# Self attention turned from stages into one pipeline over token tiles, with the softmax division moved behind the product with the values

## The diff under test

All blocks between cross attention and the first feed-forward head become one block. Its engines go through 14 steps; in a step, each works on several tiles at different points of their way. Nine uses of a PSUM bank per step share four banks in turn, and TensorE waits before each use until the one four places earlier has been read. Scores stay in four other banks. The bias is multiplied in by TensorE (as two fp32r parts against stacked identities) and no longer added by VectorE. Keys are spread by ScalarE over two heads instead of eight, with products of 32 rows. The weights are turned undivided; 16 more small products per tile with a block of ones give the sums in the output's layout, and VectorE takes the reciprocal there and multiplies. Inverse roots come from Ln and Exp with a Newton step, per tile for the second norm. Rows of the third layer are turned, split and put into gate logits within the same steps; the first two heads' weights are split early. Loads are issued beside the work.

```diff
-def norm_finish(nc, stats, mv, rstd, sem, tag):       # Sqrt on ScalarE, reciprocal on VectorE
-    ...
-def self_attention(nc, d, s, sb, ps, sem):            # the blocks shown above
+def self_attention(d, s, sb, sem):
...
+    def uses_in(step):
+        kinds = [("X", step), ("O", step - 3), ("QK", step), ("Y", step - 3), ("V", step - 2), ("X2", step - 4), ("L", step - 5),
+                 ("T0", step - 2), ("T1", step - 2)]
+        return [(kind, n) for kind, n in kinds if has(n)]
+    order = [use for step in range(STEPS) for use in uses_in(step)]
...
+    def bank(use):
+        return s["late_ps"][:, 4 + place[use] % 4, :]
...
+    def norm_of(v, n, mv, ve, rstd, newt, steps, base, log):
+        v.wait_ge(log, n)
+        v.scalar_tensor_tensor(out=newt, in0=ve, scalar=1.0, in1=rstd, op0=ALU.mult, op1=ALU.mult).then_inc(steps, 1)
+        ...                                            # three more small operations
...
+    def act_program(act, beside):
...
+        for step in range(STEPS):
+            if has(step - 3):                          # T0, T1: turned weights out of PSUM
...
+            if has(step):                              # X, then qs, then the keys of two heads
...
+            if has(step - 1):
+                n = step - 1
+                act.wait_ge(e_step, 2 * n + 2)
+                e = E[:, n % 2, :, :].rearrange("p h k -> p (h k)")
+                act.activation(e, e, ACT.Exp).then_inc(p_ready, 1)
+            if has(step - 2):                          # V into the block-diagonal VB, two copies
...
+            if has(step - 4):                          # X2 into xs2, then its high part xH
...
+            if has(step - 5):                          # Exp of the gate logits
...
+            if has(step - 3):
+                n = step - 3
+                act.wait_ge(n2, 7 * n + 3)
+                act.activation(rstd2[:, n:n + 1], ve2[:, n:n + 1], ACT.Ln).then_inc(n2_log, 1)
+                act.wait_ge(n2_log, 2 * n + 1)
+                act.activation(rstd2[:, n:n + 1], rstd2[:, n:n + 1], ACT.Exp, scale=-0.5).then_inc(n2_log, 1)
+            beside(step)
...
+        def softmax(n):
+            scores = psA.rearrange("p s (h k) -> p s h k", k=TQ)
+            v.wait_ge(s_full, n + 1)
+            v.tensor_reduce(mx.rearrange("p (s h) -> p s h", s=4), scores, AX.X, ALU.max).then_inc(e_step, 1)
...
+            v.tensor_tensor(E[:, n % 2, :, :].rearrange("p (s h) k -> p s h k", s=4), scores,
+                            mx.rearrange("p (s h) -> p s h", s=4).unsqueeze(3).to_broadcast([P, 4, 4, TQ]), ALU.subtract).then_inc(e_step, 1)
+
+        def normed(n):
+            full(v, ("O", n))
+            v.reciprocal(oR[:, :], bank(("O", n))[:, DM:2 * DM]).then_inc(r_step, 1)
...
+            v.tensor_tensor(oT[:, n % 2, :, :].rearrange("p m q -> p (m q)"), bank(("O", n))[:, 0:DM], oR[:, :], ALU.mult).then_inc(o_out, 1)
...
+        for step in range(STEPS):
+            if has(step - 3):
+                normed(step - 3)
+            if has(step - 1):
+                softmax(step - 1)
+            if has(step - 3):
+                output(step - 3)                       # residual, bn_stats, bn_aggr, + EPS
+            if has(step - 3):
+                n = step - 3
+                norm_of(v, 2 * n + 2, mv2, ve2[:, n:n + 1], rstd2[:, n:n + 1], newt[:, n:n + 1], n2, 7 * n + 3, n2_log)
...
+    def pe_program(pe):
+        def use(kind, n):
+            i = place[(kind, n)]
+            o = bank((kind, n))
+            if i >= 4:
+                pe.wait_ge(*bank_read(i - 4))
...
+            elif kind == "O":
+                pe.wait_ge(t_out, 2 * n + 2)
+                pe.wait_ge(v_out, 2 * n + 2)
...
+                        for x, rows in ((0, VB[:, n % 2, b, p, :]), (DM, ones[:, :])):
+                            mm = pe.matmul(o[row0:row0 + 2 * DK, x + c:x + c + TQ], rows,
+                                           pT[:, n % 2, 2 * (p % 4) + p // 4, b * TQ:b * TQ + TQ], start=True, stop=True,
+                                           skip_group_check=True)
...
+        def scores(n):
...
+            for strip in range(4):
+                pe.matmul(psA[:, strip, :], ident2R[:, :], alibiR[:, strip * DM:strip * DM + DM], start=True, stop=False,
+                          skip_group_check=True)
+            for m in range(KT):
+                for strip in range(4):
+                    rows = slice(32 * strip, 32 * strip + 32)
                     for b in range(2):
...
+                        mm = pe.matmul(psA[tok_rows(b), strip, m * P:m * P + P], qs[rows, r, m, b * TQ:b * TQ + TQ],
+                                       kbd[rows, r, m, b, :, :].rearrange("p h k -> p (h k)"), start=False, stop=True,
+                                       skip_group_check=True)
+            mm.then_inc(s_full, 1)
+        for step in range(STEPS):
+            begun = False
+            for kind, n in uses_in(step):
+                if kind != "X" and not begun and has(step - 1):
+                    scores(step - 1)
+                begun = begun or kind != "X"
+                use(kind, n)
```

More of the change, by code:

```diff
@@ L60, in constants @@
     alibi = slopes[None, :, None] * dist[:, None, :]
-    alibi = np.where((dist <= 0)[:, None, :], alibi, np.float32(-1e30)).reshape(TQ, H * TQ)
+    alibi = np.where((dist <= 0)[:, None, :], alibi, np.float32(-1e30))
+    alibi = alibi[:, [8 * m + 2 * strip + i for strip in range(4) for m in range(2) for i in range(2)], :].reshape(TQ, H * TQ)
     return {
@@ L69, in constants @@
         "c_alibi": np.concatenate([alibi, alibi]).astype(np.float32),
+        "c_ident2": (part[:, None] % TQ == part[None, :] % TQ).astype(np.float32),
+        "c_parity": (part[:, None] // DK % 2 == np.arange(2)[None, :]).astype(np.float32),
     }
@@ L758, in _ @@
                     pe_use(pe, use)
-def norm_finish(nc, stats, mv, rstd, sem, tag):
[L763 to L778, removed]
@@ L781, in known @@
 def known(i, least):
     return not isinstance(i, int) or i >= least
-def self_attention(nc, d, s, sb, ps, sem):
[L792 to L862, removed]
-                for k in range(KT):
[L864 to L870, removed]
@@ new lines, in self_attention, with part_of, has, bank_read @@
+def self_attention(d, s, sb, sem):
+    x1, x2, ident, psA = s["x1"], s["x2"], s["ident"], s["late_ps"][:, 0:4, 0:DM]
+    PAIRS, STEPS = H // 2, NT + 6
+    shared = s["f_pT"].rearrange("p h n q -> p (h n q)")
+    taken = [0]
+    def part_of(size):
+        taken[0] += size
+        assert taken[0] <= FH * NT * P
+        return shared[:, taken[0] - size:taken[0]]
+    kbd = part_of(2 * 512).rearrange("p (r m b h k) -> p r m b h k", r=2, m=KT, b=2, h=2)
+    E = part_of(2 * H * TQ).rearrange("p (r h k) -> p r h k", r=2, h=H)
+    pT = part_of(2 * PAIRS * P).rearrange("p (r g q) -> p r g q", r=2, g=PAIRS)
+    VB = part_of(2 * 2 * PAIRS * 2 * DK).rearrange("p (r b g e) -> p r b g e", r=2, b=2, g=PAIRS)
+    alibi = part_of(H * TQ)
+    oT = part_of(2 * KT * P).rearrange("p (r m q) -> p r m q", r=2, m=KT)
+    wproj = part_of(KT * DM).rearrange("p (k n) -> p k n", k=KT)
+    w = s["a_w"] = sb("a_w", [P, KT, 3 * DM], F32)
+    alibiR = sb("a_alibiR", [P, H * TQ], F32R)
+    ident2 = sb("a_ident2", [P, P], F32)
+    ident2R = sb("a_ident2R", [P, P], F32R)
+    parity = sb("a_parity", [P, 2], F32)
+    xn = sb("a_xn", [P, 2, DM], F32)
+    xs = sb("a_xs", [P, 4, KT, P], F32)
+    qs = sb("a_qs", [P, 2, KT, P], F32)
+    xn2 = sb("a_xn2", [P, 2, DM], F32)
+    xs2 = sb("a_xs2", [P, 2, KT, P], F32)
+    mx = sb("a_mx", [P, H], F32)
+    ones = sb("a_ones", [P, 2 * DK], F32)
+    oR = sb("a_oR", [P, KT * P], F32)
+    mv1, mv2 = sb("a_mv1", [P, NT, 2], F32), sb("a_mv2", [P, NT, 2], F32)
+    ve1, ve2 = sb("a_ve1", [P, NT], F32), sb("a_ve2", [P, NT], F32)
+    rstd1, rstd2 = sb("a_rstd1", [P, NT], F32), sb("a_rstd2", [P, NT], F32)
+    newt = sb("a_newt", [P, NT], F32)
+    xH, xL, lex = s["f_xH"], s["f_xL"], s["f_lex"]
+    w_in, alibi_in, small_in, wproj_in, sel_in = sem("w_in"), sem("alibi_in"), sem("small_in"), sem("wproj_in"), sem("sel_in")
+    s["qkw_in"], s["gate_in"] = sem("qkw_in"), sem("gate_in")
+    zeroed, alibi_hi, alibi_lo, ident2_ready = sem("a_zeroed"), sem("a_alibi_hi"), sem("a_alibi_lo"), sem("a_ident2_ready")
+    n1, n1_log, xn_ready = sem("a_n1"), sem("a_n1_log"), sem("a_xn_ready")
+    uses_full = sem("a_uses_full")
+    xs_ready, qk_out, v_out = sem("a_xs_ready"), sem("a_qk_out"), sem("a_v_out")
+    s_full, e_step, p_ready, r_step, ones_set = sem("a_s_full"), sem("a_e_step"), sem("a_p"), sem("a_r_step"), sem("a_ones_set")
+    t_out, o_out, y_out = sem("a_t_out"), sem("a_o_out"), sem("a_y_out")
+    n2, n2_log, xn2_ready = sem("a_n2"), sem("a_n2_log"), sem("a_xn2_ready")
+    xs2_ready, xh_ready, xl_ready, l_exp = sem("a_xs2_ready"), sem("f_xh"), sem("f_xl"), sem("f_l_exp")
+    s["xl_ready"], s["xh_ready"], s["l_exp"] = xl_ready, xh_ready, l_exp
+    def has(n):
```

(277 more changed lines are left out.)

197 lines of the change are left out of this document (31 added, 166 removed).

## The computation

```python
x = x + xattn(ctx_1024, layernorm(x), mask, ...)
x = x + attn(layernorm(x), W_attn, W_proj)
x = x + ffn(layernorm(x), q_w, k_w, v_w, o_w, sel_v_w, sel_o_w, route_scale)

def attn(x, W_attn, W_proj):          # 16 heads of 16 features
    q, k, v = split(einsum('btc,fc->btf', x, W_attn), 3)
    scores = einsum('bhqd,bhkd->bhqk', q, k) / sqrt(16)
    scores = scores + where(causal, slopes * (key - query), -inf)
    y = einsum('bhqk,bhkd->bhqd', softmax(scores), v)
    return einsum('btc,oc->bto', y.reshape(b, t, c), W_proj)
```

## Where the time went without the edit

| | |
|---|---|
| median of 3 runs | 1436.17 us |
| profiled execution, its own time | 1437.27 us |
| its span | 1435.5 us, mean granted TensorE clock 0.965 |
| busy over the span | TensorE 92%, VectorE 66%, ScalarE 57%, GpSimd 45% |
| 829 to 857 us | TensorE busy 15.33 us of 28, clock 0.76, 286 GB/s |
| 857 to 928 us | TensorE busy 44.70 us of 71, clock 0.84; GpSimd 44.43, VectorE 40.14, ScalarE 23.66 |
| 928 to 958 us | TensorE busy 17.42 us of 30, clock 0.67 |
| 958 to 1000 us | TensorE busy 35.62 us of 42, clock 0.86 |

### One profiled run, no edit

The page is one execution under the profiler, slowest core; times in us unless marked ns, Lnnn a source line. Parts: engine busy times, 40 slices in busy tenths (PEclk is TensorE's granted clock), DMA queues, the critical chain, the costliest instruction groups (busy, mean ns, idle before and its releaser), DMA issues. The chain is left out here.

```text
span 1435.5 us, 35221 instructions
## 1 busy us (share of the span) xinstructions
PE 1326.0 (92%) x14106; PEld 1107.5 (77%) x14106; DVE 951.1 (66%) x2474; ACT 824.3 (57%) x1509; POOL 649.5 (45%) x513
## 2 busy tenths in 40 slices
PE   6889999999999999999999955668899999999997
PEld 5578988898889888988898823357677777777775
DVE  7466677667766766676667234736967766777677
ACT  4357767767777677676776713445634444444442
POOL 2624333434253334343432005732257776777664
PEclk9989999999999999999999987969989999999999
DMA  4413223322332333223331250000011011110000
GB/s 127 119 49 86 73 73 80 92 66 73 79 84 73 73 79 86 72 75 79 79 79 42 49 224 1 2 0 1 1 59 59 20 41 59 59 49 11 1 0 30
DMA packets 70146, 86.35 MB, mean 60 GB/s; under 512 B 18289, under 2 KB 56801, under 8 KB 68705
## 3 DMA queue, kind: packets, MB, share of 16 engines
q1 hardware_dynamic: 69984, 84.12, 21.1%
HBM read 54.72 MB, written 3.15 MB: 40 GB/s over the span
## 5 line engine op out<-in xcount | busy, mean ns | idle before, releaser
L455 ACT ACTIVATE pT<-ps,mcols 128x512 f32<-128x512 f32 (+1 forms) x416 | 309.4, 776 | 94.0 <-PE ps L388 56.5
L511 POOL TENSOR_TENSOR cL<-ctx,cH 128x512 fp32r<-128x512 f32 (+1 forms) x64 | 123.0, 1922 | 441.1 <-ACT cH L414 359.2
L467 DVE TENSOR_TENSOR kHL<-ps,kHL 64x512 fp32r<-64x512 f32 (+2 forms) x256 | 146.6, 573 | 190.9 <-ACT kHL L427 186.3
L474 DVE CUSTOM_DVE_ANT_0 ps<-ps,mneg 128x512 f32<-128x512 f32 (+1 forms) x384 | 232.1, 650 | 33.6 <-PE ps L351 31.3
L387 PE MATMUL ps<-qh,kHL 128*128 128x256 f32 (+1 forms) x832 | 218.9, 286 | 0.1
L388 PE MATMUL ps<-q,k 128*128 128x256 f32 (+1 forms) x832 | 214.5, 281 | 0.0
L1465 ACT ACTIVATE f_part<-f_psU,f_gate 128x256 f32<-128x256 f32 x256 | 107.6, 471 | 162.2 <-PE f_psU L1583 162.2
L351 PE MATMUL ps<-kHL,qh 128*128 128x512 f32 (+2 forms) x512 | 174.9, 375 | 8.6 <-issue 5.3
L1424 POOL TENSOR_TENSOR f_acc<-f_acc,f_part 128x512 f32<-128x512 f32 x128 | 165.5, 1293 | 31.6 <-ACT f_part L1465 31.4
L1482 DVE SCALAR_TENSOR_TENSOR f_vh<-f_psV,f_gate,f_vh 128x128 f32<-128x128 f32 x448 | 155.2, 346 | 8.1 <-PE f_psV L1555 1.1
L387 PEld LDWEIGHTS ps<-qh,kHL 128*128 128x128 f32 (+1 forms) x832 | 153.7, 185 | 8.1 <-ACT pT L455 1.5
(11 more groups left out here) (206 smaller groups left out, 2925.1 us busy)
## 6 DMA issues: line engine op xcount, KB each, us to landing
k<-kHL SPq DMA_DIRECT2D x192, 128.0 KB, 2.4
ctx<-in_ctxT SPq DMA_DIRECT2D x32, 512.0 KB, 4.6
vraw<-in_vw SPq DMA_DIRECT2D x8, 1024.0 KB, 5.1
oraw<-in_ow SPq DMA_DIRECT2D x8, 1024.0 KB, 7.2
ctx<-in_ctxT SPq DMA_DIRECT2D x16, 321.0 KB, 3.7
ctx<-in_ctxT SPq DMA_DIRECT2D x16, 256.0 KB, 4.3
m<-in_mask SPq DMA_DIRECT2D x16, 200.1 KB, 3.9
q_store<-pT SPq DMA_DIRECT2D x2, 1024.0 KB, 4.9
```

The source lines that it names most:

```text
L455: act.activation(pT[0:kw, g % PTR, c], psS[0:kw, u % 3, :], ACT.Exp, bias=s["mcols"][0:kw, 1, t, b:b + 1], scale=s["mcols"][0:kw, 0, t, b: ...
L467: v.tensor_tensor(kHL[par][other, 2 * i + g, k0:k0 + w], bank(n)[rows, 0:w], kHL[par][rows, 2 * i + g, k0:k0 + w].bitcast(F32), ALU.subtra ...
L474: v.tensor_tensor_reduce(bank(n)[:, 0:w], bank(n)[:, 0:w], bias, 1.0, -3e38, ALU.add, ALU.max, mx[:, par, i, c:c + 1]).then_inc(maxed, 1)
```

## Measured

Run time stayed within half a per cent, up by 0.28%.

The changed kernel takes 1442.89 us, the median of 20 runs (1438.40 to 1445.25), beside 1437.95 us for the kernel before in 20 runs of its own: ratio 1.0028, 95% interval 1.0019 to 1.0037.

A forecast was written before the change was run, and what follows sets the result against it. It took a chain of barriers and hand-offs as the bound: start 29 us less, loop 15 to 20 more, tail 2 less, so 13 less, plus 1 from early split weights. It predicted 1422 us, range 1402 to 1441.

The forecast's parts named there:

- a full step: One of six steps of the loop carrying projections and the next layer's work: about 12 us with hand-offs.
- the tail: After the loop, second norm, turning and splitting by tile: about 26 us, 2 less than before.
- the loop: The softmax tiles, 60 us for eight before: forecast 75 to 80 us, 15 to 20 more.
- the strongest way to the other side: Ln and Exp may reload ScalarE's tables each step: full steps of 15 us, 1444 us; no separate chance given.
- all ways to a slower kernel together: Chance given that the changed kernel is slower than the one before: 0.17.
- the stretch: From cross attention's last statistics to the first head's split weights: 134 us before, about 121 forecast.
- scores and output products: TensorE's part of the cycle through the shared banks in a step: some 3.5 us.
- The cycle's other terms: Per step: division 1.8 + 0.5, maximum and subtraction 2.4, exponential 1.1, ScalarE's copies up to the turned weights some 3 us.
- 13 us of forecast gain: From cross attention's end to the first head's split weights: about 121 us instead of 134.
- two of 8 to 10: The first two steps, put at 8 to 10 us each, shorter than the six full ones.
- the start: Cross attention's end to first softmax: 46 us before, forecast some 17, about 29 us gained.

## Review

### Why the prediction was wrong

**The main cause is a pair of table loads in each step, on the path.** The second norm takes its inverse root by Ln and Exp, per tile, between exponentials of the softmax. In the changed kernel's trace each Ln and each such Exp is preceded by a load of 1.283 us, 16 loads or 20.5 us in the eight steps. In seven steps they stand on ScalarE ahead of the copies of the turned weights, TensorE's output products wait for these copies, 25.5 us in all, and the next division and softmax wait for the products; in the eighth they hold up the second norm of the last tile. With one set that serves both functions loaded ahead, and all else unchanged, the kernel took 1414.37 us instead of 1442.89, and that wait fell to 7.4 us. With 16 loads put back at a place where ScalarE waited anyway, it took 1413.45 us. So the loads cost what they cost by where they stand.

**The step that failed** is the assumption, made without a row for it, that Ln and Exp would go without reloads: the forecast of 12 us for a full step and 26 us for the tail has no term for them. The runs showed some 2.7 us for each of the eight pairs, 21.6 us, five pairs in the loop and three in the tail. The reloads were named as the strongest way to the other side, at 1444 us, and all ways to a slower kernel together were given a chance of 0.17. That 1444 us came within about 1 us of the measured time is partly luck: it put a full step at 15 us and the stretch at 142, and they took 12.7 to 13.9 and 135.4.

The trace of before had the price: loads of 1283 ns, where its lines 778 (Sqrt) and 997 (Exp) follow one another. From its groups of instructions, 760 to 985 us:

```profile
L778 ACT ACT_TABLE_LOAD x2 | 2.6, 1283 | 18.1 <-PEq L1664 14.8 <-PEq L916 3.3
...
L997 ACT ACT_TABLE_LOAD x1 | 1.3, 1283 | 0.0
```

The Trainium skill, ScalarE: Activation LUTs, section "Table sets: the hidden batching unit", says that one set has both functions, so that Ln followed by Exp is one load. The traces agree only where that set was loaded by name (one load in the stretch); left to automatic placement there were two loads per pair. The Trainium skill, ScalarE: Activation LUTs, section "What ACT_TABLE_LOAD costs", gives about 1.283 us for the load plus a drain of about 1.38, 2.66 us for every switch. Here the load takes 1.283 us, but the activation follows it within 0.02 us and two loads lengthened a middle step by 2.7 us at the same clock (12.69 against 9.98), so 1.35 us each, and the measurement decides.

**A second term was put at nothing: TensorE's clock.** About 7 us of the 28.5 that one table set gave go with it. In the changed kernel TensorE waited 3.0 to 3.9 us for the turned weights in each of seven steps, and in five of these the output products then ran at a granted clock of 0.50, the lower of its levels of 1.2 and 2.4 GHz: 1.96 us instead of 1.15, on the path. In the tail projection and values took 2.04 and 2.03 us instead of 1.10 and 1.15, in a chain that has nothing beside it. With five idle products put into each of these waits, and all loads kept, the kernel took 1439.62 us, 3.3 us less; three steps of the loop and one of the tail got shorter by some 0.85 us each, another of the tail by 0.7. These 4 us are shown by a run; the other 3 us or so, all in the tail, are read from the rows alone. Loads and clock together are 28.4 us. The stretch itself got only 25.8 us shorter with one table set, as its start and first step took 2.5 us longer there; the other 2.7 of the 28.5 us lie outside the stretch or between the profiled runs and the medians.

**A third term was mis-sized, the other way.** The forecast put some 3.5 us of scores and output products into the cycle of a step. Without the reloads a step was 9.98 us: the output products took 1.2 us of it, and the scores (0.69 us, with the bias 1.4) ran while ScalarE was still copying. The cycle's other terms held: with 1.2 instead of 3.5 they add up to 10.0 us. The loop was then 67.1 us, not 75 to 80, and the whole stretch 109.6 us against a forecast of 121. With this size and the reloads' 20.5 us, the 13 us of forecast gain would have become about 4 (134 - 109.6 - 20.5), and the clock took that.

**The sum of the loop was wrong as written.** Six full steps of 12 us and two of 8 to 10 make 88 to 92 us, not 75 to 80; by its own terms the forecast would have had a stretch of some 133 us and hardly a gain. The trace has two shorter steps (4.6 and 9.2 us), five full ones and 2.5 us of the last softmax between the ends of the loop; with 12 us for a full step that is 76. So 75 to 80 suits a count that the prediction doesn't state, and that it lay so near the 82.3 us measured is luck: the reloads and the clock made up for the scores.

**What held:** the start. Loads issued beside the work, no barriers and one tile instead of eight brought the first softmax 15.3 us after cross attention instead of 46.0; the forecast was 17. The tail was forecast at 26 us and took 37.8; without the reloads it took 25.4, so what it left out is what failed there.

**What stays open:** why automatic placement took two sets for the pair is not shown. In the profiled runs the stretch itself lost 1.4 us, the first head won 1.0 back, and 2.6 us of the difference lie ahead of the stretch, where the code is unchanged. The end of cross attention lay at 831.1 us before, at 833.7 after, at 834.3 with one table set, and at 831.1 again with the idle products added. This varies from run to run here and isn't laid to the change.

### What to carry to other kernels

When a function moves into a loop on ScalarE, count which table it needs beside the functions already there, and look for loads in the trace; a set that holds all of them, loaded by name, took 18 loads down to 1 here. Where loads must stay, put them behind a wait, not ahead of a copy that another engine needs: 16 loads were free at one place and cost some 21.6 us at another. In a pipeline of steps the engines' busy time says little (TensorE was busy 9.7 of 12.7 us in a middle step); sum the hand-offs that return to the same point.

### What the runs showed of the hardware

Sixteen products of 32 rows by 64 columns, whose scores go to four banks, took 0.69 us per tile at a granted clock of 1.00, and the bias, now multiplied in by TensorE, 0.7 more. The four products per tile of 128 rows over a block-diagonal matrix that they replace had 20.7 us for eight tiles, 2.6 us per tile, at a mean granted clock of 0.84.

A low clock cost time only where the slowed products were on the path. Queries and keys at a clock of 0.54 took 3.68 us instead of 2.05, beside VectorE's division and softmax, and raising the clock left that step as long as before (12.69 against 12.72 us). Output products at 0.50 took 1.96 us instead of 1.15 with VectorE waiting for them, and there the higher clock made the step 0.85 us shorter.
